# One tile in 32 of the gathers of layers two and three fetched row by row by SyncE and ScalarE

## What was changed

Of the 32 tiles of a turn, GpSimd no longer gathers one, tile 0 of slot 3. Its 128 rows are fetched by 128 DMAs of one row (256 bytes) each: SyncE issues rows 0 to 63, in four parts of 16 with the index loads between them, and ScalarE rows 64 to 127, in two parts of 32. The byte offset of each row is formed once, in the preparation: VectorE multiplies the indices by 256, and they pass through a small table in HBM into one partition, `wanted`. Both engines load eight offsets at a time into registers and use each as the source address of a DMA. They begin the rows of a turn once TensorE has finished the last step of the turn before, and TensorE's step in slot 3 waits for four semaphores more. In layer three ScalarE's two parts stand between its small copies.

```diff
+SINGLE_R, SINGLE_K = RING - 1, 0
+SINGLE_GROUP = 8
+ROW_BYTES = 4 * F
...
+        single_tab = nc.dram_tensor("single_tab", [TURNS, P], I32).ap()
...
+                    sp.dma_start(singles[:, :], src_singles).then_inc(singles_in, 16)
...
+                    sp.wait_ge(singles_placed, 1)
+                    sp.dma_start(single_tab, singles_at[:, :]).then_inc(singles_stored, 16)
...
+                    dve.wait_ge(singles_in, 16)
+                    dve.tensor_scalar(singles_at[:, :], singles[:, :], float(ROW_BYTES), None,
+                                      ALU.mult).then_inc(singles_placed, 1)
...
-        def gather_rows(pool, layer, table, dest, landed, used):
+        def gather_rows(pool, layer, table, dest, landed, used, singles=()):
...
+                        if (r, k) in singles:
+                            continue
                         pool.indirect_dma_start(
                             dest[:, r, k, :], None, table[:, :],
                             bass.IndirectOffsetOnAxis(ap=idx[:, r, k:k + 1], axis=0)).then_inc(landed[r], 16)
...
+        def single_rows(eng, kind, wanted, table, dest, turn, parts, in_place):
+
+            flat = table.bitcast(U8).rearrange("(a n) f -> a (n f)", a=1)
+            for first in range(parts.start, parts.stop, SINGLE_GROUP):
+                _, offsets = nc.values_load_multi_w_load_instructions(
+                    wanted[0:1, bass.ds(turn * P + first, SINGLE_GROUP)], engines=[kind], min_val=0,
+                    max_val=(NP - 1) * ROW_BYTES,
+                    skip_runtime_bounds_check_because="identifiers of nodes are smaller than the table")
+                for p, offset in enumerate(offsets):
+                    eng.dma_start(dest[first + p:first + p + 1, SINGLE_R, SINGLE_K, :].bitcast(U8),
+                                  flat[0:1, bass.ds(offset, ROW_BYTES)]).then_inc(in_place, 16)
...
+                wanted = sb(ph, f"wanted{layer}", [1, TURNS * P], I32)
+                wanted_in = sem(f"l{layer}_wanted_in")
+                sp_parts = [slice(q * 16, q * 16 + 16) for q in range(4)]
+                act_parts = [slice(64, 96), slice(96, P)]
+                sp_rows_in = [sem(f"l{layer}_sp_rows_in{h}") for h in range(2)]
+                act_rows_in = [sem(f"l{layer}_act_rows_in{h}") for h in range(2)]
...
-                        load_indices(sp, landed)
+                        def load_index(i, r):
+
+                            hold(sp, landed[r], (LANDED - 16 * (r == SINGLE_R)) * i)
+                            sp.dma_start(idx[:, r, :], src_steps[bass.ds(RING * i + r, 1), :, :]
+                                         .rearrange("s p k -> p (s k)")).then_inc(idx_in[r], 16)
+
+                        sp.wait_ge(singles_stored, 16)
+                        sp.dma_start(wanted[:, :], single_tab.rearrange("(a t) p -> a (t p)", a=1)).then_inc(wanted_in, 16)
+                        sp.wait_ge(wanted_in, 16)
+                        sp.wait_ge(table_stored, 16 * CHUNKS * layer)
+                        for i in first_loop_last(sp, TURNS):
+                            hold(sp, seg_done, RING * i)
+                            for r in range(RING):
+                                single_rows(sp, mybir.EngineType.SP, wanted, table, rows_of, i, sp_parts[r],
+                                            sp_rows_in[r // 2])
+                                if not (isinstance(i, int) and i == TURNS - 1):
+                                    load_index(i + 1, r)
 
                     @block.gpsimd
                     def _(pool):
                         pool.wait_ge(table_stored, 16 * CHUNKS * layer)
-                        gather_rows(pool, layer, table, rows_of, landed, seg_done)
+                        gather_rows(pool, layer, table, rows_of, landed, seg_done, ((SINGLE_R, SINGLE_K),))
...
+                            act.wait_ge(wanted_in, 16)
+                            act.wait_ge(table_stored, 16 * CHUNKS * layer)
                             for i in first_then_loop(act, TURNS):
                                 hold(act, pair_turned, i)
                                 nc.scalar.activation(h_pair[:, :, :], h_nm[:, bass.ds(2 * i, 2), :],
                                                      ACT.Copy).then_inc(pair_staged, 1)
+                                hold(act, seg_done, RING * i)
+                                for h in range(2):
+                                    single_rows(act, mybir.EngineType.Activation, wanted, table, rows_of, i,
+                                                act_parts[h], act_rows_in[h])
 
                     if layer == 3:
                         @block.scalar
                         def _(act):
 
+                            act.wait_ge(wanted_in, 16)
                             for i in first_then_loop(act, TURNS):
                                 pair = bass.ds(2 * i, 2)
                                 hold(act, pair_turned, i)
                                 nc.scalar.activation(h_pair[:, :, :], h_nm[:, pair, :], ACT.Copy).then_inc(pair_staged, 1)
                                 if isinstance(i, int):
                                     act.wait_ge(table_stored, 16 * CHUNKS * layer)
+                                hold(act, seg_done, RING * i)
+                                single_rows(act, mybir.EngineType.Activation, wanted, table, rows_of, i, act_parts[0],
+                                            act_rows_in[0])
                                 hold(act, pair_turned, i + 1)
                                 hold(act, own_done, i)
                                 nc.scalar.activation(h_pair_t[0:F, :], ps_pair[:, 0:2 * P],
                                                      ACT.Copy).then_inc(pair_t_ready, 1)
+                                single_rows(act, mybir.EngineType.Activation, wanted, table, rows_of, i, act_parts[1],
+                                            act_rows_in[1])
...
-                                pe.wait_ge(landed[r], LANDED * i + 16 * tiles_of(s))
+                                if r == SINGLE_R:
+                                    for h in range(2):
+                                        pe.wait_ge(sp_rows_in[h], 512 * i + 512)
+                                        pe.wait_ge(act_rows_in[h], 512 * i + 512)
+                                    pe.wait_ge(landed[r], (LANDED - 16) * i + 16 * (tiles_of(s) - 1))
+                                else:
+                                    pe.wait_ge(landed[r], LANDED * i + 16 * tiles_of(s))
...
+        "src_singles": ids["src"][SINGLE_R * K + SINGLE_K::RING * K],
```

More of the change, by code:

```diff
@@ L11 @@
 I32 = mybir.dt.int32
+U8 = mybir.dt.uint8
 P = 128
@@ L86, in tiles_of, with gnn_kernel @@
     return LAST_TILES if isinstance(s, int) and s == SUPERS - 1 else K
-def gnn_kernel(nc, x_in, src_steps, src_rows, src_cols, dst_cols, edge_t, w0bd, w1ab, w1c, w2x, wihx, whx,
+def gnn_kernel(nc, x_in, src_steps, src_singles, src_rows, src_cols, dst_cols, edge_t, w0bd, w1ab, w1c, w2x, wihx, whx,
                w21, b21, w22, b22, eps_in, wl3, wr3b, out):
@@ L180, in gnn_kernel @@
         dinv_stored = lasting_sem("dinv_stored")
+        singles_stored = lasting_sem("singles_stored")
         (centered, squared, var_ready, rooted, normed, table_stored, ln_small) = (
@@ L281, in gnn_kernel @@
             eps_c = sb(ph, "eps_c", [P, 1])
+            singles = sb(ph, "singles", [TURNS, P], I32)
+            singles_at = sb(ph, "singles_at", [TURNS, P], I32)
             ps_deg = psum(ph, "ps_deg", [P, 512])
@@ L304, in gnn_kernel @@
             dinv_ready, dinv_turned = sem("dinv_ready"), sem("dinv_turned")
+            singles_in, singles_placed = sem("singles_in"), sem("singles_placed")
             def stretch(eng, low, high):
```

## What the kernel has to compute

```python
# layer two
neigh = segment_sum(feat[edge_src], edge_dst, num_segments=N_NODES)
h = (1.0 + eps[0]) * feat + neigh
h = maximum(h @ W1 + b1, 0.0) @ W2 + b2
# layer three
agg = segment_sum(x[src], dst, num_segments=N_NODES)
mean = agg / maximum(cnt, 1.0)[:, None]
out = relu(mean @ W_l.T + b_l + x @ W_r.T)
# around every layer
h = maximum(layernorm(x), 0.0)
x = x + layer(h)
```

## The kernel as it stood

| What | Before |
|---|---|
| device time, median of 3 runs | 9329.25 us (9327.71 to 9332.46) |
| profiled execution: its own time | 9324.75 us |
| profiled execution: its span | 9322.9 us |
| busy share of the span: TensorE, VectorE, ScalarE, GpSimd | 53%, 39%, 18%, 71% |
| GpSimd, the gathers of layers two and three (3322 indirect DMAs) | 3134.1 us busy, 943 ns each |
| mean granted TensorE clock, share of full speed | 0.558 |
| stretch from 5700 to 6100 us: TensorE, VectorE, GpSimd busy | 101.24, 58.12, 302.49 us |
| share of the DMA engines in that stretch | 0.13 |
| index loads of SyncE (624, 4 KB each), median from issue to landing | 1.6 us |

### One profiled run, no edit

The page is one execution under the profiler, slowest core; times in us unless marked ns, Lnnn a source line. Parts: engine busy times, 40 slices in busy tenths (PEclk is TensorE's granted clock), DMA queues, the critical chain, the costliest instruction groups (busy, mean ns, idle before and its releaser), DMA issues. The chain is left out here.

```text
span 9322.9 us, 145773 instructions
## 1 busy us (share of the span) xinstructions
PE 4947.9 (53%) x31445; PEld 4531.2 (49%) x31446; DVE 3647.6 (39%) x7396; ACT 1656.6 (18%) x4731; POOL 6573.0 (71%) x6906
## 2 busy tenths in 40 slices
PE   6888888888676666666665222222223222222223
PEld 5777777777566666666665222222223222222223
DVE  9888888888544333333334111111113111111112
ACT  4455555555431000000002000000001000000000
POOL 3677777777426777777775777777774777777777
PEclk6666666666655555555556555555556555555555
DMA  8221122121542111111111111111111111111111
GB/s 329 54 54 55 54 55 55 54 55 54 156 151 59 42 42 43 42 42 43 42 41 27 27 27 27 27 27 27 27 27 32 27 27 27 27 27 27 27 27 37
DMA packets 528946, 476.52 MB, mean 51 GB/s; under 512 B 366105, under 2 KB 370347, under 8 KB 526812
## 3 DMA queue, kind: packets, MB, share of 16 engines
q0 software_dynamic: 212608, 218.99, 10.4%
q1 hardware_dynamic: 314328, 254.96, 9.6%
q10 hardware_dynamic: 1925, 1.58, 0.1%
HBM read 332.70 MB, written 142.29 MB: 51 GB/s over the span
## 5 line engine op out<-in xcount | busy, mean ns | idle before, releaser
L1270 POOL DMA_INDIRECT h_rows<-h_tab,idx x3322 | 3134.1, 943 | 1115.1 <-issue 1011.7
L1825 PE MATMUL ps_seg<-hot,h_rows 128*64 128x80 f32 x6656 | 987.1, 343 | 3022.3 <-DMA h_rows<-h_tab,idx 2948.8
L1825 PEld LDWEIGHTS ps_seg<-hot,h_rows 128*64 128x64 f32 x6656 | 896.0, 227 | 3132.6 <-issue 2281.6
L917 POOL DMA_INDIRECT sorted_tab<-msg,row_at x1661 | 1590.5, 958 | 658.9 <-issue 498.3
L1270 POOL DMA_INDIRECT a_rows<-a_tab,idx x1661 | 1567.0, 943 | 535.0 <-issue 505.3
L1752 DVE TENSOR_TENSOR acc_t<-acc_t,ps_seg 64x80 f32 x416 | 95.6, 230 | 3022.2 <-PE ps_seg L1825 3022.2
L807 PE MATMUL ps_at<-next_at,lo_t 128*128 128x98 f32 x3328 | 1027.8, 405 | 324.2 <-ACT next_at L870 276.5
L807 PEld LDWEIGHTS ps_at<-next_at,lo_t 128*128 128x128 f32 x3328 | 755.2, 280 | 376.3 <-issue 261.9
L835 PE MATMUL ps_msg<-u_win,hot_t 128*128 128x64 f32 x3328 | 830.1, 345 | 10.4 <-DVE hot_t L740 10.2
L1441 PE MATMUL ps_seg<-hot,act_rows 128*65 128x80 f32 x3328 | 492.5, 341 | 635.4 <-ACT act_rows L1514 635.4
L1441 PEld LDWEIGHTS ps_seg<-hot,act_rows 128*65 128x65 f32 x3328 | 449.2, 229 | 681.9 <-issue 681.9
(11 more groups left out here) (226 smaller groups left out, 7300.8 us busy)
## 6 DMA issues: line engine op xcount, KB each, us to landing
sorted_tab<-acc_t SPq DMA_DIRECT2D x16, 4030.0 KB
landed_rows<-sorted_tab SPq DMA_DIRECT2D x124, 520.0 KB
lo_row<-lo_tab SPq DMA_DIRECT2D x209, 256.0 KB
h_rows<-h_tab,idx POOLq DMA_INDIRECT x3322
ends_of<-edge_t SPq DMA_DIRECT2D x208, 132.0 KB
sorted_tab<-msg,row_at POOLq DMA_INDIRECT x1661
a_rows<-a_tab,idx POOLq DMA_INDIRECT x1661
idx<-src_steps SPq DMA_DIRECT2D x624, 4.0 KB, 1.6
```

What stands on the lines that cost most here:

```text
L917: pool.indirect_dma_start(sorted_tab[:, :], bass.IndirectOffsetOnAxis(ap=row_at[:, r, k:k + 1], axis=0), msg[:, r, k, :], None).then_inc(s ...
L1270: pool.indirect_dma_start(dest[:, r, k, :], None, table[:, :], bass.IndirectOffsetOnAxis(ap=idx[:, r, k:k + 1], axis=0)).then_inc(landed[r ...
L1825: last = pe.matmul(ps_seg[0:F, b, 0, 0:W], rows_of[:, r, k, :], hot[:, b, k, :], start=(k == 0), stop=(k == K - 1))
```

## A guess before measuring

The row-fetch loop was to bound each turn: SyncE 40.8 us, ScalarE perhaps 41, above GpSimd's 38.8. Against the present 40.04 us, 104 x (41 - 40.04) = 100 us are added: 9430 us, range 9195 to 9850.

## Timing with the edit

New time over old: 0.9867, so faster.

The changed kernel takes 9203.54 us (median of 6 runs, 9200.3 to 9208.82) against 9328.55 us before (median of 6 runs beside it). The ratio is 0.9867 with a 95% interval of 0.9854 to 0.9879: 125 us or 1.3% faster. The prediction was 9430 us with a range of 9195 to 9850; the time lies inside the range, but on the other side of the kernel before.

The account below looks back on a forecast made before the run.

Parts of the forecast that it names:

- GpSimd's issues set the pace: Layers two and three: GpSimd issues a gather every 1.25 us without a gap; 104 fewer give back 130 us if nothing else binds.
- a second loop stands beside it: SyncE's rows, from one turn's last step to the next turn's: 40.8 us, above the 38.8 us GpSimd would need.
- 64 rows at 0.51 = 32.6 us: SyncE's row issues in each turn: 0.51 us from one to the next, 32.6 us of the 40.8 us loop.
- The other terms: Rest of SyncE's loop: index loads 1.5 us, register loads 2.4, landing 1.6, TensorE's step with its drain 2.7.
- 8 register loads: SyncE's loads of row offsets in a turn: eight at 0.3 = 2.4 us, a guess from a 0.96 us gap.
- three index loads: Index loads on the path of SyncE's loop in a turn: three at about 0.5 = 1.5 us.
- ScalarE, which was feared to bind at 41 us: ScalarE's rows: no index loads, but an issue of 0.45 us against SyncE's 0.33, so it may bind at 41 us or more.
- this way to the other side: Cheaper addresses or one-row transfers bring rows to 0.47 us or less; the loop hides, 9205 us; faster by over 0.2%: chance 0.41.

## Review

### Why the prediction was wrong

The forecast was that the kernel becomes slower, 9430 us; it became faster, from 9328.55 to 9203.54 us. A turn is four slots of eight tiles, and the two layers have 104 turns.

**That GpSimd's issues set the pace, and what one is worth, was right.** The forecast put the saved gathers at 104 x 1.25 = 130 us if nothing else binds. The stretches of gathers in the two layers shrank by 128.3 us in the traces. The main cause of the 125 us is GpSimd's issue time of one gather in 32, 1.25 us in each turn: with the row fetches and the gather both in place the kernel took 9334.44 us, 1.0006 (0.9996 to 1.0015) of the kernel before, and with 31 gathers and no row fetches at all 9205.39 us, against 9203.54 with them. The Trainium skill ("DMA: Bandwidth & Descriptors", section "Rules for kernel authors") says that spreading DMAs over SyncE, ScalarE and GpSimd gains no bandwidth and saves only the sequencers' issue time; these two runs agree, for the issue time of 1.25 us in a turn is the whole gain.

**That a second loop stands beside it was right.** The forecast said that SyncE's rows, from the end of one turn's last step to the same step of the next turn, form a loop that GpSimd has to keep pace with once it is the longer one. With 96 rows on SyncE the turn rose to 47.48 us and the time to 10099 us, with waits of 28.87 us of TensorE for the rows.

**The step that failed is the cost of a row: "64 rows at 0.51 = 32.6 us".** On the chip a row costs SyncE (6.00 - 0.23 - 0.74) / 15 = 0.335 us from one issue to the next (16 rows in 6.00 us, without the last issue and one register load, 0.69 us and the register operation of 0.05 us ahead of it), so 64 rows are 21.4 us. The 0.51 us came from two issues of layer zero that write 128 partitions each and have a register operation and a move ahead of each issue. The second of them, in the kernel before (duration in ns):

```profile
L665 SPq FUSED_REGOPS  x1: 37/37/37, 248.7 to 248.7; - x1
L665 SPq MOVE u_win<-u_tab x1: 29/29/29, 248.8 to 248.8; - x1
L665 SPq DMA_DIRECT2D u_win<-u_tab x1: 333/333/333, 248.8 to 248.8; - x1
```

Two things are cheaper here. The issue of a one-row, one-partition DMA lasts 228 ns, against 333 ns for one over 128 partitions: 0.105 us. And the source address needs only the move, since the offsets lie ready in bytes; with node numbers in their place 16 rows took 7.3 to 7.4 us, 0.09 us more for each row. The two together are 0.19 us; 0.51 less 0.19 is 0.32, near the 0.335 measured. Of the two only the second was taken back in a run; the first is the difference of two durations.

**The other terms were off too, in part the other way.** Summed again with measured values, SyncE's loop is an estimated 33.3 us, against 40.8 forecast: 21.4 for the rows; 8 register loads at 0.74 = 5.9 (2.4 were forecast); three index loads at 0.71 = 2.1 (1.5 were forecast); 1.3 from the end of the last issue to TensorE's step; and 2.6 from there to the next turn's first load. The figures for the index load and the last issue are from the kernel with 96 rows on SyncE, where SyncE does not wait for gathers: 1.56 us on average from the end of a part's last issue to the next part's first, less the register load and 0.11 that the cost of a row already holds. With 96 rows the same terms give 47.1 us, and 47.48 were measured. The term for the register loads was a guess from a gap of 0.96 us and fell short by 3.5 us; had it been right in the sum, the forecast would have been still slower. ScalarE, which was feared to bind at 41 us, takes 28.3 us in layer two for its 64 rows, 0.44 us each with its loads, and about 33 us for its loop.

**Which side it falls on hangs on little.** The loop of 33.3 us hides behind the 38.7 us of GpSimd's 31 gathers with 5.4 us to spare, 0.08 us for each of the 64 rows. The register operation of 0.09 us for each row uses that up: with node numbers in place of the byte offsets the turn was 39.47 us and the kernel took 9277 us, 0.6% faster than before and not 1.3%. The forecast named this way to the other side ("a row to 0.47 us or less on both engines ... 9205 us") and came within 2 us of the time by it, but gave it less weight than the dearer row. The trace before held a hint: 0.18 of the 0.51 us lay between the two issues, with the register operation that the diff takes off these engines. Without its 0.09 us, a figure known only from the later run, the row is at 0.42 us already.

### What to carry to other kernels

Where one engine's issue of DMAs sets the pace, work moved to idle queues can be worth that engine's issue time in full, as here, as long as the new loop (its wait to start, all its issues, the landing, the consumer's step) is shorter than the turn that remains. Price such an issue by its own instructions, the DMA and each register operation before it, and by a transfer of the same shape, not by the distance of two issues of another shape. With thousands of small issues, arithmetic on the issuing engine counts: forming the offsets ahead on an engine that has them all at once gave 0.09 us for each row, and more than half of the gain hung on it.

### What the runs showed of the hardware

- The issue of one row of 256 bytes into one partition lasted 228 ns on SyncE and 224 ns on ScalarE, the issues of SyncE over 128 partitions shown here 333 ns. The index load of SyncE over 128 partitions lasted 333 ns in layers two and three of the kernel before and of the one without rows, and 362 ns where rows are issued. The cause is open: in layer one of the kernel before index loads took 363 ns with no rows beside them.
- A register operation cost more than its duration: 37 ns in the trace, 0.09 us in the distance of the rows.
- A load of eight words into registers took 0.69 us on SyncE (0.75 on ScalarE), one word 0.28 us. The Trainium skill ("DMA: Bandwidth & Descriptors", section "Latency and other measured facts") gives about 600 ns as the least that a `tensor_load` takes. The trace does not agree: the loads of one word of SyncE in layer zero last 275 to 280 ns here.

Eight words, in the changed kernel, and one word, in the kernel before:

```profile
L1691 SPq TENSOR_LOAD <-wanted x342: 684/690/790, 5400.3 to 7047.2; - x171
```

```profile
L597 SPq TENSOR_LOAD <-meta x2: 275/278/280, 249.2 to 250.8; - x2
```

- 128 one-row DMAs in a turn beside 31 indirect ones disturbed nothing: a gather lasts 943 ns with and without them.
